# Mixture-of-experts columns with the expert innermost, six groups of 512 columns instead of eight of 384, and a new order of steps

**Trace summary.** The page is one execution under the profiler, slowest core; times in us unless marked ns, Lnnn a source line. Parts: engine busy times, 40 slices in busy tenths (PEclk is TensorE's granted clock), DMA queues, the critical chain, the costliest instruction groups (busy, mean ns, idle before and its releaser), DMA issues.

```text
span 1140.0 us, 18065 instructions
## 1 busy us (share of the span) xinstructions
PE 1036.8 (91%) x5670; PEld 764.3 (67%) x5670; DVE 815.8 (72%) x1895; ACT 426.6 (37%) x1282; POOL 272.9 (24%) x293
## 2 busy tenths in 40 slices
PE   6676989989898999989899998989999898998998
PEld 5464757667576766757676675767667576776666
DVE  4576876948778696877769687786958778694732
ACT  1324342523425252442525244252523425252321
POOL 0103131221313123131312313131231313122221
PEclk9878999999999999999999999999999999999999
DMA  9330000000000000000000000000000000000000
GB/s 353 148 129 2 19 1 25 1 7 18 0 23 0 23 0 10 13 0 23 0 23 0 9 14 0 23 0 23 0 6 17 0 23 0 10 1 1 5 5 6
DMA packets 13254, 27.43 MB, mean 24 GB/s; under 512 B 3424, under 2 KB 9760, under 8 KB 12576
## 3 DMA queue, kind: packets, MB, share of 16 engines
q1 hardware_dynamic: 13216, 26.94, 6.8%
HBM read 24.84 MB, written 2.10 MB: 24 GB/s over the span
## 4 chain that ended last, share of the span: by engine, by line
PE 48%; DVE 31%; issue 13%; ACT 6%; DVEq 1%; POOL 1%; DMA 0%; ACTq 0%; SPq 0%; POOLq 0%
DVE q_rotary L1202 9%; PE ps_y L795 9%; DVE conv L1305 8%; PE ps_g L772 7%; PE ps_u L772 6%; PE ps L667 5%; ACT probs L893 3%; PE ps L658 3%; DVE gu L1373 2%; PE ps L743 2%; PE ps_t L785 2%; PE ps L609 2%; DVE probs L1218 2%; PE ps L728 2%; DVE neg_max L1222 1%
## 5 line engine op out<-in xcount | busy, mean ns | idle before, releaser
L1052 POOL TENSOR_TENSOR h<-gu,e_w 128x384 f32<-128x384 f32 x128 | 107.4, 839 | 499.3 <-DVE gu L1377 499.3
L772 PE MATMUL ps_g<-w_sb,xnT 128*128 128x384 f32 x480 | 182.6, 503 | 20.2 <-DVE gu L1377 19.2
L795 PE MATMUL ps_y<-w_sb,hT 128*128 128x256 f32 x768 | 187.2, 384 | 0.6 <-ACT hT L979 0.6
L772 PE MATMUL ps_u<-v_sb,xnT 128*128 128x384 f32 x480 | 174.4, 486 | 0.0
L795 PEld LDWEIGHTS ps_y<-w_sb,hT 128*128 128x128 f32 x768 | 141.3, 191 | 24.9 <-ACT hT L979 0.8
L972 ACT ACTIVATE g_th<-ps_g 128x384 f32<-128x384 f32 x120 | 58.2, 485 | 236.0 <-PE ps_u L772 236.0
L1202 DVE TENSOR_TENSOR q_rotary<-ps,c_sb 32x512 f32<-32x512 f32 (+1 forms) x192 | 133.1, 693 | 9.9 <-ACT qT L884 4.5
L772 PEld LDWEIGHTS ps_g<-w_sb,xnT 128*128 128x128 f32 x480 | 84.3, 192 | 74.8 <-DVE gu L1377 35.9
L772 PEld LDWEIGHTS ps_u<-v_sb,xnT 128*128 128x128 f32 x480 | 91.3, 190 | 63.9 <-issue 0.6
L1305 DVE SCALAR_TENSOR_TENSOR conv<-xpad,p_sb,conv 128x128 f32<-128x128 f32 (+1 forms) x288 | 133.0, 527 | 0.6 <-ACT conv L929 0.5
L1373 DVE SCALAR_TENSOR_TENSOR gu<-g_th,ps_g 128x384 f32<-128x384 f32 x120 | 66.0, 550 | 85.6 <-ACT g_th L972 85.2
(11 more groups left out here) (158 smaller groups left out, 1503.9 us busy)
## 6 DMA issues: line engine op xcount, KB each, us to landing
w_sb<-w SPq DMA_DIRECT2D x2, 3072.0 KB, 18.2
ctx_sb<-ctxT SPq DMA_DIRECT2D x16, 256.0 KB, 2.7
v_sb<-v SPq DMA_DIRECT2D x1, 3072.0 KB, 19.1
x_in<-xt SPq DMA_DIRECT2D x16, 128.0 KB, 2.1
x_res<-xt SPq DMA_DIRECT2D x16, 128.0 KB, 2.0
w_sb<-w_o SPq DMA_DIRECT2D x1, 2048.0 KB, 10.0
out<-x SPq DMA_DIRECT2D x16, 128.0 KB, 1.7
win_sb<-w_in SPq DMA_DIRECT2D x1, 1160.0 KB, 12.1
```

The lines of the kernel that those rows point to most:

```text
L772: ins = mm(bank[:, 0:GW], xnT[:, 2, c, :], w[:, c, g * GW:(g + 1) * GW], start=(c == 0), stop=(c == DC - 1))
L795: ins = mm(ps_y[:, 0:D], hT[:, g % 2, c, :], w2_sb[:, g * GC + c, :], start=(g == 0 and c == 0), stop=(g == G - 1 and c == GC - 1))
L1052: gp.tensor_tensor(h[:, g % 2, :].rearrange("p (e f) -> p e f", e=EG), gu[:, g % 2, :].rearrange("p (e f) -> p e f", e=EG), e_w[:, g * EG: ...
```

**Old kernel.**

| | before |
|---|---|
| median of 3 runs | 1140.44 us (1138.31 to 1141.11) |
| profiled execution, its own time | 1141.79 us |
| its span | 1140.0 us |
| TensorE matmuls busy | 1036.8 us (91%) |
| VectorE busy | 815.8 us (72%) |
| ScalarE busy | 426.6 us (37%) |
| GpSimd busy | 272.9 us (24%) |
| granted TensorE clock, mean | 0.981 |

**Reference program.**

```python
x = x + cross_attention(layernorm(x), ctx, seg_id)   # 16 heads, 128 keys
x = x + mamba_scan(layernorm(x))                     # convolution of 4 taps, scan over 64 positions
x = x + moe(layernorm(x))                            # below

def moe(x, wg, w1, v1, w2):          # 32 experts, 96 columns each, 8 chosen
    weights, idx = top_k(softmax(x @ wg.T), 8)
    weights = weights / weights.sum()
    for each token, each chosen expert e:
        h = silu(x @ w1[e]) * (x @ v1[e])
        out += weights[e] * (h @ w2[e])
```

**Change tried.** The hidden columns are laid out with the expert innermost, so a group holds 16 of the 96 hidden columns of all 32 experts; the GpSimd product then repeats all of `e_w` along the group instead of repeating four of its values 96 times each. A group has 512 columns, a tile six groups. The two lists with experts and scan in them are written anew. In the full turns `conv0` stands behind `sc0` instead of ahead of it, and `gu3` stands directly behind `sc1` and ahead of `rc0`, `conv1` and `conv2`.

```diff
-EG = 4
-GW = EG * F
-G = E // EG
+FG = 16
+GW = FG * E
+G = F // FG
...
-ORDER = ["kv", "trm", "lg", "trb", "qc", "gu0", "kt", "qup0", "bc", "gu1", "tr0", "qup1", "xp", "gu2", "dn0",
-         "tr1", "z", "gu3", "tr2", "conv0", "sc0", "dn1", "tr3", "sc1", "rc0", "conv1", "conv2", "gu4", "rc1", "dn2",
-         "decay", "pt0", "conv3", "cth", "dn3", "gu5", "tr4", "pt1", "xh", "dn4", "gu6", "pv", "tr5", "scan", "ln1",
-         "gu7", "tr6", "scanT", "dn5", "so", "ln3", "tr7", "wide", "ao", "dn6", "ln2", "dn7", "moe_out"]
+ORDER = ["kv", "trm", "lg", "trb", "qc", "gu0", "kt", "qup0", "bc", "gu1", "tr0", "qup1", "xp", "dn0", "z", "gu2",
+         "tr1", "sc0", "conv0", "dn1", "sc1", "gu3", "rc0", "tr2", "conv1", "conv2", "dn2", "rc1",
+         "decay", "gu4", "pt0", "conv3", "cth", "tr3", "dn3", "pt1", "xh", "gu5", "tr4", "pv", "dn4", "scan", "ln1",
+         "tr5", "scanT", "so", "ln3", "wide", "ao", "ln2", "dn5", "moe_out"]
...
-CLOSING_ORDER = ["trm", "trb", "lg", "kv", "gu0", "bc", "xp", "gu1", "tr0", "z", "gu2", "conv0",
-                 "conv1", "conv2", "dn0", "tr1", "decay", "gu3", "tr2", "dn1", "conv3", "cth", "gu4", "tr3", "dn2",
-                 "xh", "gu5", "scan", "tr4", "dn3", "gu6", "dn4", "tr5", "scanT", "gu7", "dn5", "tr6", "so", "ln3",
-                 "tr7", "dn6", "dn7", "moe_out"]
+CLOSING_ORDER = ["trm", "trb", "lg", "kv", "gu0", "bc", "xp", "gu1", "tr0", "z", "conv0",
+                 "conv1", "conv2", "dn0", "decay", "gu2", "tr1", "dn1", "conv3", "cth", "gu3", "tr2", "dn2",
+                 "xh", "gu4", "scan", "tr3", "dn3", "scanT", "gu5", "tr4", "so", "ln3", "dn4",
+                 "tr5", "dn5", "moe_out"]
...
-                    gp.tensor_tensor(h[:, g % 2, :].rearrange("p (e f) -> p e f", e=EG),
-                                     gu[:, g % 2, :].rearrange("p (e f) -> p e f", e=EG),
-                                     e_w[:, g * EG:(g + 1) * EG].unsqueeze(2).to_broadcast([P, EG, F]), ALU.mult)\
+                    gp.tensor_tensor(h[:, g % 2, :].rearrange("p (f e) -> p f e", e=E),
+                                     gu[:, g % 2, :].rearrange("p (f e) -> p f e", e=E),
+                                     e_w[:].unsqueeze(1).to_broadcast([P, FG, E]), ALU.mult)\
...
-        "w1": chunks(a(L0_ffn_w1).transpose(1, 0, 2).reshape(D, E * F)).reshape(P, -1),
-        "v1": chunks(a(L0_ffn_v1).transpose(1, 0, 2).reshape(D, E * F)).reshape(P, -1),
-        "w2": chunks(a(L0_ffn_w2).reshape(E * F, D)).reshape(P, -1),
+        "w1": chunks(a(L0_ffn_w1).transpose(1, 2, 0).reshape(D, E * F)).reshape(P, -1),
+        "v1": chunks(a(L0_ffn_v1).transpose(1, 2, 0).reshape(D, E * F)).reshape(P, -1),
+        "w2": chunks(a(L0_ffn_w2).transpose(1, 0, 2).reshape(E * F, D)).reshape(P, -1),
```

**After the run.** Slower: a run takes 16.9% more time than it did.

| | before | after |
|---|---|---|
| median | 1140.78 us (4 runs) | 1336.46 us (1330.71 to 1337.91, 4 runs) |
| ratio, 95% interval | | 1.1685 [1.1649, 1.172] |
| span of the profiled execution | 1140.0 us | 1334.2 us |
| mean granted TensorE clock | 0.981 | 0.914 |
| one full turn, mean of 14 | 66.93 us | 80.29 us |

The change costs 195.7 us. The turn is read from the starts of VectorE's one addition of the residual to the attention output in each tile: from the second to the last, 114.57 to 1051.64 us before and 112.63 to 1236.69 after, over 14. So of the 194.2 us by which the two spans differ, 187 are lost in the full turns (14 x 13.36) and 9 behind them, and 2 are won ahead of them.

A forecast was written before the change was run, and what follows sets the result against it. TensorE and VectorE were taken to bound the kernel in turn. A net +6.2 us a turn, taken as 5.3, gave +74 us over fourteen full turns, less about 2 at the end: 1212 us, range 1165 to 1240.

The forecast's parts named there:

- VectorE's wait for the tanh behind the exponentials: In each full turn, VectorE idles for gu3's tanh, which stands on ScalarE behind exponentials and conv0: +5.8 us.
- the sum: Net change of a full turn, 5.8 + 1.0 + 0.9 - 1.5 = +6.2 us.
- TensorE's stretch: Two groups fewer behind the scan's transposes, worth up to 3.9 us a turn, counted as 1.5 us saved.
- I take 5.3, since other waits will absorb some: The net of +6.2 us a full turn was lowered to 5.3 us, as other waits would absorb some.
- The larger first group: The first group, on the chain, grows from 1.29 to 1.7 us a bank: +0.9 us a turn.
- Four longer groups: In VectorE's stretch, operations of 0.54 us grow by a third, two in each group: about +1 us a turn.
- The turns at the end: The turns behind the fourteen full ones were to save about 2 us in all.

**Why the prediction missed.**

The prediction was 1212 us, within 1165 to 1240; measured were 1336. The direction was right and the amount was not: 196 us lost where 72 were forecast.

- **VectorE's wait for the tanh behind the exponentials: right.** VectorE now runs `gu3` right behind the second row maximum, and its tanh stands on ScalarE behind sixteen exponentials and a convolution tap. 5.8 us a turn were forecast from the lengths on ScalarE before, 5.75 us were measured.
- **The step that failed: the sum followed ScalarE's new order for one reader only.** It asked what VectorE would wait for, and took TensorE's stretch as shortened by 1.5 us. The same list on ScalarE holds two copies that TensorE's down products need. One stands behind that same tanh, and TensorE waits 4.89 us. The other stands behind the tanh of the convolution, while TensorE's list now has the product that needs it ahead of the steps that the scan needs; before, the product that needed such a copy stood behind them. In one turn the transposes were through at 645.1, the copy began at 649.31, TensorE waited 4.85 us, and VectorE 6.50 us for what came after. On this the Trainium skill, "TensorE: Matmul & The Clock Gate", section "Architectural detail: the array is 16× 32×32, not 1× 128×128", says that ScalarE and VectorE are strict first-in first-out; the trace agrees, with a ready copy held 4.2 us behind a tanh that was not ready.
- **Left out: the clock.** Behind these two waits the granted clock is 0.54 and 0.50, and a product of 1.89 us takes 3.48 and 3.78. With products that nobody reads in the two waits, and the orders unchanged, the kernel took 1268.3 us: 68 us of the loss are the slow clock.
- **"I take 5.3, since other waits will absorb some": wrong way.** The down product behind the first wait, 1.6 us longer at the slow clock, delayed the next group, and VectorE waited 1.55 us for that group's tanh. With the first wait taken away the second did not shrink either, 5.22 us in place of 4.85. A full turn lost 13.4 us.
- **Smaller terms.** The larger first group was to cost 0.9 us; from the start of its products to VectorE's first operation on it took 3.47 us before and 4.53 after, so 1.1. Four longer groups were to cost about 1 us, though the terms given for them (a third of 0.54 us, two operations each) make 1.4; an operation went from 0.55 to 0.69 us, so 1.1. TensorE's stretch from the scan's transposes to the next turn was to save 1.5; in one traced turn it saved 0.9, as 1.6 us of waits stand in it that were filled before. The turns at the end were to save 2 us; from the last attention to the end it took 9 us more.
- **The layout was taken as free.** With the layout alone, in the old order and with eight groups of 384 columns, the kernel took 1165.8 us, 24 more than before.

In the traced turn, 13.1 us longer than one of the kernel before, the terms that the sum had come to 7.0 us by their measured sizes (5.75, 1.1 and 1.1, less 0.9). What it did not have is the stretch from the end of VectorE's part of the convolution's tanh to the scan's transposes, 4.9 us longer, and the wait of 1.55; with these it is 0.4 us too much, which lies in smaller differences.

The main cause is the place of four of ScalarE's steps in the new order: the first convolution tap, the tanh of `gu3`, and the copies of `tr2` and `tr3`. With those four moved on ScalarE alone, and layout, groups and the other engines' orders as changed, the kernel took 1193.1 us: 143 of the 196 us came back. With the copy of `tr3` alone ahead of the convolution's tanh it took 1266.6 us, with the other three alone moved (the tap ahead of the first eight exponentials, the tanh and the copy ahead of the second eight) 1248.8. Some 55 of the 68 us of the slow clock lie within these 143, as with unread products in the waits of both kernels the four moves took the time from 1268.3 to 1179.5 us, 88.8 less. Of the remaining 52 us the layout accounts for about 24 if its cost adds up as in the old order. What makes the other 28, some 9 of them behind the full turns, the six groups of 512 columns or the order of the other engines, was not separated; unread products in the waits that were left gave 13.6 us of the 52 back.

**What to carry to other kernels.**

An order of steps that several engines share has to be read once for each engine, and for each step whose result another engine needs: what stands ahead of it in that engine's own list, and when can that start? Price a wait of TensorE with what runs behind it, not only with its length. If moved steps make a kernel slower, move them back on one engine alone, as that shows the guilty list in one run.

**What the runs showed of the hardware.**

**TensorE's clock.** Behind an idle time of 4.85 us the granted clock stood at 0.50, the lower level of 1.2 GHz, for the 5.07 us of one whole stretch; with this idle time and the one ahead of it in the turn filled with work that nobody reads, it stood at 1.00, and the kernel became 68 us faster. The Trainium skill, "TensorE: Matmul & The Clock Gate", section "Part 1: The HAM clock gate (the "warmup" mystery)", puts it so: "the default state is throttled, and activity releases the throttle"; the trace agrees in these two stretches. The clock was also low behind short waits, and not in each turn: behind a wait of 1.6 us two products took 2.35 and 2.40 us in one turn of the kernel before, with a granted clock of 0.61 over 4.38 us, and 1.56 and 1.45 in the next, with 1.00. So what follows a wait of the same length cost 1.7 us more or not. With the layout alone, where one product on GpSimd took 0.17 us longer, ten of the 14 full turns took 68.25 us, where nine of the kernel before took 66.12.

**GpSimd's product with a broadcast operand.** The same 128x384 elements took 839 ns as 4 rows of 96 with one weight repeated along each row, and 1010 ns as 12 rows of 32 with all 32 weights in each row. Whether the shorter rows or the weight that changes with each element make the difference was not separated.
